# Causal mask of attention: from a select on GpSimd to matmuls on TensorE, with the order of GpSimd's side work changed

**Profile.** The page is one execution under the profiler, slowest core; times in us unless marked ns, Lnnn a source line. Parts: engine busy times, 40 slices in busy tenths (PEclk is TensorE's granted clock), DMA queues, the critical chain, the costliest instruction groups (busy, mean ns, idle before and its releaser), DMA issues. The chain is left out here.

```text
span 1830.8 us, 32982 instructions
## 1 busy us (share of the span) xinstructions
PE 1512.6 (83%) x12046; PEld 760.9 (42%) x12046; DVE 1162.9 (64%) x3220; ACT 893.7 (49%) x1272; POOL 464.0 (25%) x686
## 2 busy tenths in 40 slices
PE   6992889999999999999999958510799967888898
PEld 5550223333333323333332325310688844566676
DVE  3746878888888888878888407610466666211675
ACT  2430456666666666666666633400577734311443
POOL 2471554433121211212111223067111100520011
PEclk9995789999999999999999978855899979999999
DMA  8278221515022040401400026122777700677001
GB/s 293 109 226 205 91 96 49 126 63 103 15 52 61 20 80 29 85 15 29 84 15 28 25 87 195 59 83 106 84 87 84 83 16 0 212 272 258 24 35 46
DMA packets 102096, 166.22 MB, mean 91 GB/s; under 512 B 23564, under 2 KB 72460, under 8 KB 100788
## 3 DMA queue, kind: packets, MB, share of 16 engines
q1 hardware_dynamic: 83124, 113.15, 26.4%
q0 software_dynamic: 16016, 47.33, 8.0%
q10 hardware_dynamic: 2800, 3.64, 0.6%
HBM read 107.50 MB, written 56.47 MB: 90 GB/s over the span
## 5 line engine op out<-in xcount | busy, mean ns | idle before, releaser
L970 ACT ACTIVATE at_pr<-ps 128x1024 f32<-128x1024 f32 (+3 forms) x640 | 541.6, 893 | 316.1 <-PE ps L932 315.6
L1006 DVE TENSOR_REDUCE at_mx<-ps 128x1 f32<-128x512 f32 x768 | 485.5, 684 | 95.2 <-PE ps L876 90.0
L1003 DVE CUSTOM_DVE_ANT_0 at_seen<-ps,later 128x384 bf16<-128x384 f32 (+3 forms) x512 | 229.7, 486 | 22.5 <-issue 19.4
L932 PE MATMUL ps<-bq,bk 64*128 64x512 f16 (+3 forms) x1280 | 224.6, 348 | 0.0
L794 POOL TENSOR_SCALAR_AFFINE_SELECT at_pr<-at_pr 128x256 f32<-128x256 f32 x256 | 102.7, 406 | 476.0 <-ACT at_pr L970 473.1
L928 PE MATMUL ps<-sqk 64*128 64x512 f16 (+3 forms) x1280 | 179.6, 349 | 0.0
L928 PE MATMUL ps<-at_sqk 64*128 64x512 f16 (+3 forms) x1280 | 178.0, 350 | 0.8 <-ACT at_pr L970 0.6
L876 PE MATMUL ps<-sqk 64*128 64x512 f16 (+3 forms) x640 | 121.0, 375 | 57.1 <-DVE at_mx L1006 32.8
L910 PE MATMUL ps<-at_pr,at_vl 128*32 128x512 f32 (+3 forms) x1280 | 150.0, 540 | 1.4 <-POOL at_pr L794 1.2
L910 PE MATMUL ps<-at_pr,vl 128*32 128x512 f32 (+3 forms) x1280 | 150.4, 542 | 0.0
L876 PE MATMUL ps<-at_sqk 64*128 64x512 f16 (+3 forms) x640 | 114.2, 354 | 23.2 <-DVE at_mx L1006 14.4
(11 more groups left out here) (272 smaller groups left out, 2273.4 us busy)
## 6 DMA issues: line engine op xcount, KB each, us to landing
mi_tz<-d_z SPq DMA_DIRECT2D x32, 1024.0 KB, 7.1
ex_xr<-d_rows SPq DMA_DIRECT2D x39, 256.0 KB, 8.8
d_rows<-at_nil POOLq DMA_DIRECT2D x31, 322.0 KB
d_va<-st_va SPq DMA_DIRECT2D x8, 1024.0 KB, 4.3
d_o<-at_oc POOLq DMA_DIRECT2D x32, 256.0 KB, 2.4
at_pw<-in_w POOLq DMA_DIRECT2D x24, 256.0 KB, 3.3
d_w<-at_ph POOLq DMA_DIRECT2D x24, 256.0 KB, 2.4
exw<-d_w SPq DMA_DIRECT2D x8, 768.0 KB, 13.0
```

The source lines that it names most:

```text
L932: ins = pe.matmul(ps[:, 2 * f + r, off:CH], g.bk[half[r], b, k], g.bq[half[r], b, q], start=False, stop=True)
L970: act.activation(pr[:, n % 2, f, :, off:CH], ps[:, 2 * f:2 * f + 2, off:CH], ACT.Exp, scale=INV_SCALE).then_inc(exp_done[f], 1)
L1003: ins = dve.tensor_tensor_reduce(seen[:, turn, r, 0:n], src, g.later[:, CH - n:CH], 1.0, LOWEST, ALU.add, ALU.max, dst)
L1006: ins = dve.tensor_reduce(dst, src, AX.X, ALU.max)
```

**Starting point.**

- time, median of 3: 1834.98 us (1832.57 to 1835.74)
- profiled execution, its own time / its span: 1832.57 us / 1830.8 us
- TensorE busy: 1512.6 us, 83%
- VectorE busy: 1162.9 us, 64%
- ScalarE busy: 893.7 us, 49%
- GpSimd busy: 464.0 us, 25%
- the 256 mask operations on GpSimd (L794): 102.7 us, 406 ns each

**Computes.**

```python
c_kv = x @ W_kv_down
k_rope = _rotary_apply(c_kv @ W_k_rope, cos, sin)
k = (c_kv @ W_k_up).reshape(Bb, Tt, NH, HD)
v = (c_kv @ W_v_up).reshape(Bb, Tt, NH, HD)
q = (x @ W_q).reshape(Bb, Tt, NH, HD)
q_rope = _rotary_apply(x @ W_q_rope, cos, sin)
scores = jnp.einsum('bqhd,bkhd->bhqk', q, k)
scores = scores + jnp.einsum('bqr,bkr->bqk', q_rope, k_rope)[:, None]
scores = scores / math.sqrt(HD + D_R)
causal = jnp.triu(jnp.ones((Tt, Tt), dtype=bool), k=1)
scores = jnp.where(causal[None, None], -jnp.inf, scores)
w = jax.nn.softmax(scores, axis=-1)
attn = jnp.einsum('bhqk,bkhd->bqhd', w, v).reshape(Bb, Tt, D_MODEL)
```

**Patch.** GpSimd's select is removed. In its place TensorE adds to the scores in PSUM, for every diagonal block, the product of an identity and a mask of 0 and -1e30, both bf16 and folded into two halves of 64 rows: four matmuls of 128 columns for each half `f`. The two constants are loaded as f32 and cast by VectorE in the start phase. The weighted sum waits for the exponential directly. GpSimd now does all 24 splits ahead of its first store, one fill after each store, and loads sums and stores inverses at the end of each unit; the reciprocal of the sums moves from step 14 to step 24.

```diff
@@ phase_start
-        NLATE = 8
+        NLATE = 10
+            pool.dma_start(msk32[:, :, :], g.i["mask2"]).then_inc(late_ld, 16)
+            pool.dma_start(idn32[:, :, :], g.i["ident2"]).then_inc(late_ld, 16)
...
-                dve.tensor_copy(g.gb0[:, 1, :], craw[0:VROWS, 0, 1, 1, :]).then_inc(gate_used, 1)
+                dve.tensor_copy(g.gb0[:, 1, :], craw[0:VROWS, 0, 1, 1, :])
+                dve.wait_ge(late_ld, 16 * (NLATE + 1))
+                dve.tensor_copy(g.ident2[:, :, :], idn32[:, :, :])
+                dve.tensor_copy(g.mask2[:, :, :], msk32[:, :, :]).then_inc(gate_used, 1)
@@ phase_attention
-    INV_STEP = 14
-    SPLITS = {(0, 2): 6, (0, 3): 7, (0, 1): 2, (1, 3): 4, (1, 2): 3, (2, 3): 2}
+    INV_STEP = 24
@@ gpsimd
-            def split(n):
+            pool.wait_ge(ld[1], loaded(0, 1))
+            fetch(0)
+            for n in range(3 * E):
                 e, l = divmod(n, 3)
...
-            def mask_step(u, n, t):
-                d = u * NS + n
-                cut = slice(t * P, (t + 1) * P)
-                for f in range(2):
-                    pool.wait_ge(exp_done[f], d + 2)
-                    block_ = pr[:, n % 2, f, :, cut]
-                    pool.affine_select(block_, block_, pattern=[[0, 2], [1, P]], compare_op=ALU.is_ge, fill=nought, base=0,
-                                       channel_multiplier=-1).then_inc(masked[f], 1)
...
             def body(grp, b, last):
                 u = index(grp, b)
                 for i, qc in enumerate(ORDER[u]):
-                    if qc and (u or i):
-                        store(*divmod(u * NCH + i - 1, NCH))
-                    if i == 0 and u:
-                        load_sums(u - 1)
-                    if i == 1 and u:
-                        store_inverses(u - 1)
-                    if qc:
-                        for x in range(1 + (qc == 3)):
-                            fill(u * NCH + sum(1 + (q == 3) for q in ORDER[u][:i] if q) + x)
-                    for n in range(SPLITS.get((u, qc), 0)):
-                        split(n_split)
-                        n_split += 1
-                    for t in range(TPC):
-                        mask_step(u, ENDS[u][qc] - TPC + 1 + t, t)
-                        if qc == 0 and t == 0:
-                            store(u, i - 1)
-                if last:
-                    store(u, NCH - 1)
+                    pool.wait_ge(out_moved, u * NCH + i + 2)
+                    row = g.d_o[grp] if isinstance(grp, int) else \
+                        g.d_o[bass.ds(grp, 1)].rearrange("g p n -> (g p) n")
+                    pool.dma_start(row[:, b * T + qc * CH:b * T + (qc + 1) * CH], oc[:, i % 2, :])\
+                        .then_inc(o_stored[i % 2], 16)
+                    at = (u * NCH + i) * NIL
+                    end = min(at + NIL, ALL)
+                    pool.dma_start(d_fill[:, at:end], nil[:, 0:end - at]).then_inc(filled, 16)
+                if not last:
+                    for x in range(2):
+                        pool.wait_ge(o_stored[x], 16 * (NCH // 2) * (u + 1))
+                    pool.dma_start(sums[:, u % 2, :], sums_of(g, grp, b)).then_inc(sums_ld, 16)
+                    pool.wait_ge(inv_ready, u + 1)
+                    pool.dma_start(inverses_of(g, grp, b), inv[:, u % 2, :]).then_inc(inv_st, 16)
@@ tensor, weighted
-                    if kb >= TPC * qc:
-                        pe.wait_ge(masked[f], u * NT + diagonals(u, n) + 1)
-                    else:
-                        pe.wait_ge(exp_done[f], u * NS + n + 2)
+                    pe.wait_ge(exp_done[f], u * NS + n + 2)
@@ tensor, scores
                         ins = pe.matmul(ps[:, 2 * f + r, off:CH], g.bk[half[r], b, k], g.bq[half[r], b, q],
-                                        start=False, stop=True)
+                                        start=False, stop=t < 0)
+                    if t >= 0:
+                        for m in range(2):
+                            for r in range(2):
+                                ins = pe.matmul(ps[:, 2 * f + r, off:off + P], g.ident2[half[r], m, :],
+                                                g.mask2[half[r], m, :], start=False, stop=m == 1)
@@ constants
+    mask2 = np.tile(mask.reshape(2, 64, P).transpose(1, 0, 2), (2, 1, 1))
+    ident2 = np.tile(np.eye(P).reshape(2, 64, P).transpose(1, 0, 2), (2, 1, 1))
```

More of the change, by code:

```diff
@@ L175, in phase_start @@
         sc = sb("sc", [P, 2, KT, NB])
+        msk32 = sb("msk32", [P, 2, P])
+        idn32 = sb("idn32", [P, 2, P])
         wkv = sb("wkv", [P, KT, DC])
@@ L589, in turned @@
         return v * UNIT + (turn_slot(v, m) + 1 if m + 1 < NCH else UNIT)
-    def diagonals(u, n):
-        return sum(kb >= TPC * qc for qc, kb in STEPS[u][:n])
     def width(v, k):
@@ L714, in phase_attention @@
         pv_done = [sem(f"pv_done{f}") for f in range(2)]
-        masked = [sem(f"masked{f}") for f in range(2)]
         O, MAXB = 4, 5
@@ L797, in _ @@
[L797 to L800, removed]
             def body(grp, b, last):
-                nonlocal n_split
                 u = index(grp, b)
                 for i, qc in enumerate(ORDER[u]):
-                    if qc and (u or i):
-                        store(*divmod(u * NCH + i - 1, NCH))
-                    if i == 0 and u:
-                        load_sums(u - 1)
-                    if i == 1 and u:
-                        store_inverses(u - 1)
-                    if qc:
-                        for x in range(1 + (qc == 3)):
-                            fill(u * NCH + sum(1 + (q == 3) for q in ORDER[u][:i] if q) + x)
-                    for n in range(SPLITS.get((u, qc), 0)):
-                        split(n_split)
-                        n_split += 1
-                    for t in range(TPC):
-                        mask_step(u, ENDS[u][qc] - TPC + 1 + t, t)
-                        if qc == 0 and t == 0:
-                            store(u, i - 1)
-                if last:
-                    store(u, NCH - 1)
+                    pool.wait_ge(out_moved, u * NCH + i + 2)
@@ L2219, in adaln_two_layers @@
         g.ident = sb("ident", [P, P])
+        g.ident2 = sb("ident2", [P, 2, P], BF16)
+        g.mask2 = sb("mask2", [P, 2, P], BF16)
         g.later = sb("later", [P, CH])
@@ L2274, in constants @@
     count = np.broadcast_to(np.arange(NCK), (P, NCK))
-    return {"ident": np.eye(P), "later": later, "cs": cs, "lower": lower,
+    mask2 = np.tile(mask.reshape(2, 64, P).transpose(1, 0, 2), (2, 1, 1))
+    ident2 = np.tile(np.eye(P).reshape(2, 64, P).transpose(1, 0, 2), (2, 1, 1))
+    return {"ident": np.eye(P), "mask2": mask2, "later": later, "ident2": ident2, "cs": cs, "lower": lower,
             "falling": falling, "count": count, "lane": i[:, None]}
```

**Estimate beforehand.** The prediction took TensorE to set attention's pace: 31 us of mask matmuls less 9 us absorbed leaves 22 us, other terms close to nothing, so 1835 + 22 = 1857 us, range 1844 to 1868 us.

**Effect.** New time over old: 1.0078, so slower.

The changed kernel takes 1848.54 us (median of 7, 1843.08 to 1853.12) against 1832.57 us for the kernel before (median of 7, 1826.96 to 1836.93) beside it: a ratio of 1.0078, 95% interval 1.0055 to 1.0100, so 14 us slower by the ratio and 16 us by the two medians. The forecast was 1857 us, from 1844 to 1868 us. The profiled execution of the changed kernel took 1856.73 us, more than any of the seven timed ones.

What follows compares the result with a forecast made beforehand.

Steps and rivals of the forecast that it cites:

- TensorE sets the pace, and GpSimd's selects are hidden: Attention, 400 to 500 us: TensorE busy 94.66 of 100 us; removing GpSimd's 256 mask operations gains close to nothing.
- Four mask matmuls take 0.12 us: Attention's 128 diagonal steps, both halves: four matmuls take 0.12 us of TensorE, so 256 x 0.12 = 31 us added.
- A third of it is absorbed, 22 us remain: Attention: of 31 us added, 9 us fits TensorE's 36 us of waits for VectorE's maxima, spread over all steps; 22 remain.
- Reciprocals at step 24 leave room, the start adds under 1 us: Reciprocals at step 24 instead of 14 leave room for stores; start phase's two loads and two casts add under 1 us.
- The splits run to 280 us and stall nothing: GpSimd's 24 weight splits, back to back, take 93 us from about 186 to about 280 us; later stores stall nothing.
- The rival, no slowdown since all falls into waits: Attention: masks fall almost wholly into TensorE's waits for VectorE, so time stays at 1836 us; chance of same 0.05.

**Why the prediction was right, and where its sum was off.**

**The main cause.** The kernel became about 14 us slower (1848.5 against 1832.6 us, a ratio of 1.0078) because 1024 mask matmuls went onto TensorE, the engine that sets attention's pace, while the selects that they replace ran on GpSimd beside it. The measure is the stretch from the first to the last move of attention's outputs out of PSUM, 826.3 us before and 841.2 us after. With the selects replaced by the matmuls and all else as before it was 837.8 us; with the matmuls taken out of the changed kernel it was 825.2 us. TensorE's granted clock falls to 0.50 for a few microseconds at the end of some units, three times before, four times in the changed kernel, three times with the matmuls alone and twice without them, at about 1 us each, so units without such a fall are the cleaner measure. Such a unit, one of 8, took 108.66 us before and 110.65 us changed, 108.92 us with the matmuls taken out and 110.25 us with only the reciprocal put back to step 14. So the mask matmuls themselves cost 1.73 us a unit, about 14 us in all. A second, smaller cause is the reciprocal's later place, 0.41 us in each of six units, 2.5 us. Of the 14.9 us of the stretch, 11.3 are the masks' move (what the matmuls cost less what the selects and the early reciprocal had cost), 2.5 the reciprocal, and the last 1 us goes with the one fall of the clock more.

**"TensorE sets the pace, and GpSimd's selects are hidden."** Right in the steady units, with VectorE close behind: with its reading for the maxima halved, the kernel before had a stretch of 784.4 us. TensorE waited for a select once, for 0.4 us, in 790 us of the trace before. The units agree: the 108.92 us without masks, less the 0.41 us and plus the 0.16 us that the reciprocal costs at step 24 and at step 14, are the 108.66 us of the kernel with the selects. There is an exception that the forecast left out: in the last unit there are no maxima of a next unit to make, and the last weighted sum waited openly for the select:

```profile
1071.43 0.43 PE L910 MATMUL ps<-at_pr,at_vl 128*32 128x128 f32 x8 [0.52 <-POOL at_pr L794]
```

That unit, from the last move of the unit ahead of it to its own last, took 95.64 us with the selects and 94.35 us with no mask at all: the selects cost about 1.3 us there. The Trainium skill, Perfetto Trace Analysis, section Optimizing GPSIMD Operations, advises to prefer other engines over GpSimd where possible; here the measurement goes the other way, since 102.7 us of GpSimd's time was nearly free and about 14 us of TensorE's was not.

**"Four mask matmuls take 0.12 us."** Right: they start 0.11 us before the next group in the changed trace (472.41 and 472.52, 472.85 and 472.96), the two row halves side by side. The Trainium skill, TensorE: Matmul & The Clock Gate, section The mechanism, says that tiles of the array in different row groups overlap; this trace agrees, since the two matmuls of a pair, one on each half, start together, and the next group follows a pair of 512 columns 0.22 us after its start (476.11 and 476.33) and two pairs of 128 columns 0.11 us after.

**"A third of it is absorbed, 22 us remain."** This is the term that was mis-sized. (A third of 31 would be 10 us, not 9.) The addition is 256 x 0.11 to 0.12, 28 to 31 us, and about 14 us were measured, so half was absorbed. The forecast took the room from the waits in the rows of TensorE's matmuls alone (36 us) and put it evenly over all steps. But a wait can stand in the row of a weight load and leave the matmul's row bare, as this one in the trace before, in a step of 256 columns:

```profile
467.47 0.10 PEld L876 LDWEIGHTS ps<-sqk 64*128 64x128 f16 x2 [0.29 <-DVE at_mx L1003]
```

This gap is what hid nearly both mask sets of that step: it took 1.94 us without the masks and 1.97 us with them. The following step of 128 columns had no such gap and hid none (1.17 and 1.39 us). So in these two steps what is hidden depends on whether the next maximum's bank is already free. That the room is used up shows when the mask matmuls are issued twice: the second set costs 2.55 us a unit after 1.73 us for the first. That VectorE has a part in it shows with its reading for the maxima halved: the third and fourth chunks of a unit, which hold no reciprocal, then grow by 1.40 us instead of 0.86, but not by the full 16 x 0.11 = 1.76 us. Part of that gap is that with quick maxima the selects of the base come into the way; how the rest is divided between waits for VectorE and for ScalarE's exponentials is open.

**"Reciprocals at step 24 leave room, the start adds under 1 us."** The stores had room, but the term for the reciprocal itself was missing. At step 24 its 0.54 us stands on VectorE just ahead of reductions that TensorE needs for a bank: the wait there is 0.66 us against 0.25 us with the reciprocal at step 14, and the second chunk is 33.76 us instead of 33.35. At step 14 it had cost 0.16 us of the first chunk in the kernel before, and with the mask matmuls it costs nothing there. The start phase was as said: the first move came 1.0 us later, at 246.65 us, with the first chunk's masks in it.

**"The splits run to 280 us and stall nothing."** Borne out: they end at about 282 us in the changed trace, and with the reciprocal at step 14 in both, GpSimd's old and new order differ by 0.2 us (837.8 and 837.6 us).

**The rival, no slowdown since all falls into waits,** was wrong for the reason above: only half did.

**The sum.** In the stretch, the forecast of 22 us had 8 us too much for the mask matmuls, and it lacked the reciprocal (2.5 us at step 24, less about 1 us for what it had cost at step 14), 1.3 us gained from the selects of the last unit, and 1 us for the fall of the clock: 22 - 8 + 2.5 - 1 - 1.3 + 1 is 15.2 us, and 14.9 were measured. With the 1 us ahead of the first move that makes the 16 us of the medians. The direction and the main mechanism were forecast; that the errors partly offset each other was luck.

**What to carry to other kernels.**

An operation on an idle engine is worth only the wait at its end; price the replacement on the engine that takes it over. Price it step by step: look, at each place where it goes, for a wait that ends later than the new work, in the rows of the weight loads as well as in those of the matmuls, since an average of the idle time says neither how much nor where. And a half-microsecond operation on the second busiest engine has a price that depends on what stands behind it: moving it by ten steps cost 0.41 us of its 0.54. When whole times scatter by more than the effect, a part of the trace that repeats to a few hundredths of a microsecond can still tell it, if the granted clock is the same in what is compared.

**What was not expected of the hardware.**

A TensorE that shows 94.66 us busy in 100 took in half of some 30 us of new matmuls: its busy figure rose by 0.6 us in 100. The matmuls' durations in the timeline overlap (the four masks show 0.28 us and occupy 0.11 us), so the spacing of starts, not the busy time, is what shows the room. The Trainium skill, Perfetto Trace Analysis, section Identifying the Most-Contended Engine, warns that matmul busy time is a poor measure of how close TensorE is to its limit; this trace agrees.

The granted clock fell to 0.50 at the end of three units of the kernel before, the first time after TensorE had been busy for 0.62 of 2 us, and not at the end of others with the same order of steps. With VectorE's reading for the maxima halved it fell in no unit of the stretch, before or after the change. What decides between two such units is not shown.
